# Graph attention in the joint pass: array strips by group and column half, the middle slot in 64-row tiles, logits turned ahead of the dashes

### What does this kernel compute?

```python
def _gat_layer(x, src, dst, W, a_src, a_dst, bias, concat):   # 4 heads, 3125 nodes
    h = (x @ W).reshape(N, H, C)
    al_s = jnp.einsum('nhc,hc->nh', h, a_src)
    al_d = jnp.einsum('nhc,hc->nh', h, a_dst)
    e = jax.nn.leaky_relu(al_s[src] + al_d[dst], NEG_SLOPE)
    m = jax.ops.segment_max(e, dst, num_segments=N)
    ex = jnp.exp(e - m[dst])
    denom = jax.ops.segment_sum(ex, dst, num_segments=N)
    alpha = ex / (denom[dst] + 1e-16)
    out = jax.ops.segment_sum(h[src] * alpha[:, :, None], dst, num_segments=N)
...
def softmax_kernel(data, proj, is_query):                     # the keys' half runs in the same pass
    data_dash = jnp.einsum('bhnd,md->bhnm', data_normalizer * data, proj)
    diag = jnp.sum(data * data, axis=-1, keepdims=True) * 0.5 * data_normalizer ** 2
    m = jnp.max(data_dash, axis=(-3, -2, -1), keepdims=True)  # keys
    return ratio * (jnp.exp(data_dash - diag - m) + EPS)
...
x = x + gnn(xn) + mix(xn);  x = x + ffn(layernorm(x))
```

### Which lines change?

- The columns of a gathered row are laid out as two halves of 385: 384 values and a one in each. The four strips of the array now hold (group, column half); the two PSUM banks hold the node halves. So each slot is read once in each strip of its group.
- The middle slots go by tiles of 64 rows and 32 columns: rows 0 to 63 of the array serve the first node half, 64 to 127 the second. A middle slot's edges are therefore placed by halves of 64 partitions.
- The logits of a set shrink from 2 x 128 to 192 columns; the step that takes the larger of two is gone. The last 64 columns are turned and spread by two 64 x 64 matmuls each, beside the 128 x 128 ones, and the column maximum reads 192 columns.
- The result is stored by four DMAs instead of one, the destination logits are loaded by four instead of one, and there are two denominators.
- TensorE turns the logits before the dashes, and VectorE reduces them before the dashes' maxima.

```diff
 def edge_turn(u):
-    pe.wait_ge(zmax_done, u + 1)
+    pe.wait_ge(z3_done, u + 1)
     if u:
         pe.wait_ge(shift_done, u)
-    pe.transpose(zbank[:, 0:P], zmax[:, :], keep["ident"][:, :]).then_inc(zt_full, 1)
+    z = wt[u % 2]
+    pe.transpose(zbank[:, 0:P], z[:, 0:P], keep["ident"][:, :])
+    for a in range(2):
+        o = slice(64 * a, 64 * a + 64)
+        mm = pe.matmul(zbank[o, P:ZW], z[o, P:ZW], keep["ident"][o, o], start=True, stop=True)
+    mm.then_inc(zt_full, 1)
...
 def edge_spread(u):
     pe.wait_ge(dg_done, u + 1)
-    pe.matmul(zbank[:, P:2 * P], ones[:, :], dg[:, :], start=True, stop=True).then_inc(mrow_full, 1)
+    pe.matmul(zbank[:, ZW:ZW + P], ones[:, :], dg[:, :], start=True, stop=True)
+    for a in range(2):
+        o = slice(64 * a, 64 * a + 64)
+        mm = pe.matmul(zbank[o, ZW + P:2 * ZW], ones[o, 0:64], dg[o, o], start=True, stop=True)
+    mm.then_inc(mrow_full, 1)
...
 def edge_sums(u):
-    for v in range(2):
-        for i, (a, n) in enumerate(HALF):
-            for j in range(4):
-                g, half = j // 2, j % 2
-                o = slice(QUAD * j, QUAD * j + QUAD)
-                mm = pe.matmul(num[i][o, 0:n], wt[u % 2][:, v, o], rows[:, place(u, 2 * (half + v) + g), a:a + n],
-                               start=(v == 0), stop=(v == 1), tile_position=(0, QUAD * j), skip_group_check=True)
+    w = wt[u % 2]
+    for half in range(2):
+        for j in range(4):
+            g, c = j // 2, j % 2
+            pe.matmul(num[half][QUAD * j:QUAD * j + QUAD, 0:HALFW], w[:, 2 * QUAD * half + QUAD * g:2 * QUAD * half + QUAD * g + QUAD],
+                      rows[:, place(u, 2 * half + g), HALFW * c:HALFW * c + HALFW], start=True, stop=False,
+                      tile_position=(0, QUAD * j), skip_group_check=True)
+    for j in range(4):
+        g, c = j // 2, j % 2
+        for half in range(2):
+            o = slice(64 * half, 64 * half + 64)
+            mm = pe.matmul(num[half][QUAD * j:QUAD * j + QUAD, 0:HALFW], w[o, P + QUAD * g:P + QUAD * g + QUAD],
+                           rows[o, place(u, 4 + g), HALFW * c:HALFW * c + HALFW], start=False, stop=True,
+                           tile_position=(64 * half, QUAD * j), skip_group_check=True)
     mm.then_inc(num_full, 1)
...
 # TensorE's loop
+    if quarter == 3 and 1 <= t <= NT:
+        spread_max(t - 1)
+    if w is not None:
+        edge_turn(w)
     if quarter < 3 and 1 <= t <= NT:
         dashes(t - 1, 2 * quarter)
-    if quarter == 3 and 1 <= t <= NT:
-        spread_max(t - 1)
     if quarter == 3 and t < NT:
         k_turns(t, 0)
         k_turns(t, 1)
-    if w is not None:
-        edge_turn(w)
     if u is not None:
         edge_sums(u)
...
 # VectorE's loop
+    if nx is not None:
+        column_max(nx)
     if quarter < 3 and 1 <= t <= NT:
         maxima(t - 1, 2 * quarter)
     if quarter == 3 and t < NT:
         k_low(t, 0)
         k_low(t, 1)
-    if nx is not None:
-        column_max(nx)
...
 def store(u):
     sp.wait_ge(out_done, 2 * u + 2)
-    sp.dma_start(dram["agg1"][u * P:(u + 1) * P, :], outb[:, :]).then_inc(stored, 16)
+    for g in range(2):
+        for c in range(2):
+            j = 2 * g + c
+            sp.dma_start(dram["agg1"][u * P + 2 * QUAD * g:u * P + 2 * QUAD * g + 2 * QUAD, 384 * c:384 * c + 384]
+                         .rearrange("(a n) f -> n a f", a=2),
+                         outb[QUAD * j:QUAD * j + QUAD, :].rearrange("n (a f) -> n a f", a=2)).then_inc(stored, 16)
```

More of the change, by code:

```diff
@@ L30 @@
 TW = 32
-TROW1 = D + 1 + 2 * GH
+HALFW = D // 2 + 1
+AL1 = 2 * HALFW
+TROW1 = AL1 + 2 * GH
 TROW2 = D + 3
@@ L345, in phase_q @@
     AT = 4
-    DST = slice(D + 1 + GH, TROW1)
+    GT = P // SG
+    DST = slice(AL1 + GH, TROW1)
     HALF = ((0, 384), (384, 384))
@@ L456, in _ @@
                 sp.wait_ge(xt_out[b], 32 * ((NT - b + XB - 1) // XB))
-            sp.wait_ge(alt_out, 16 * ((NT + AT - 1) // AT))
+            sp.wait_ge(alt_out, 32 * ((NT + AT - 1) // AT))
             sp.wait_ge(q_out[0], 32 * (NT - NT // 2))
@@ L463, in _ @@
             for b in range(XN):
-                pool.memset(xn[b][:, D:D + 1], 1.0).then_inc(ones_set, 1)
+                pool.memset(xn[b][:, 0:AL1].rearrange("p (a c) -> p a c", a=2)[:, :, HALFW - 1:HALFW], 1.0).then_inc(ones_set, 1)
             def rstd_of(t):
@@ L514, in al_copy @@
                     act.wait_ge(alt_full, t - XN + 1)
-                act.activation(xn[t % XN][:, D + 1:], src, ACT.Copy).then_inc(al_done, 1)
+                act.activation(xn[t % XN][:, AL1:], src, ACT.Copy).then_inc(al_done, 1)
             def alt_copy(c):
@@ L568, in normed @@
                     dve.wait_ge(xt_full, 2 * (t - XN) + 2)
-                dve.tensor_scalar(xn[t % XN][:, 0:D], x[t % 3][:, :], mv[:, 0:1], rstd[:, 0:1],
+                dve.tensor_scalar(xn[t % XN][:, 0:AL1].rearrange("p (a c) -> p a c", a=2)[:, :, 0:D // 2],
+                                  x[t % 3][:, :].rearrange("p (a c) -> p a c", a=2), mv[:, 0:1], rstd[:, 0:1],
                                   ALU.subtract, ALU.mult).then_inc(xn_done, 1)
@@ L747, in mix_keys @@
     FIRST = 2 * P - SG
-    HALF = ((0, 384), (384, D + 1 - 384))
+    GT = P // SG
+    ZW = 6 * QUAD
     XW = 6 * VW
@@ L778, in mix_keys @@
             e, ef = s.sb2("e", [24, 2, P], I32), s.sb("ef", [24, 2, P])
-            offs, mid = s.sb("offs", [P, 24]), s.sb("mid", [P, SG])
+            offs, mid = s.sb("offs", [P, 24]), s.sb("mid", [P, 3, SH])
             rel, far = s.sb2("rel", [P, 24]), s.sb("far", [P, 24])
             pick = [s.sb(f"pick{b}", [P, 24], I32) for b in range(3)]
-            pen, ald = s.sb("pen", [P, 4, 4, 2, SH]), s.sb2("ald", [P, 4 * P])
-            wt, zmax = s.sb2("wt", [P, 2, P]), s.sb("zmax", [P, P])
-            mcol, dg, den, rden = s.sb("mcol", [P, 1]), s.sb("dg", [P, P]), s.sb("den", [P, 1]), s.sb("rden", [P, 1])
+            pen, ald = s.sb("pen", [P, 24, SH]), s.sb2("ald", [P, 3, GT, QUAD])
+            wt = s.sb2("wt", [P, ZW])
+            mcol, dg, den, rden = s.sb("mcol", [P, 1]), s.sb("dg", [P, P]), s.sb("den", [P, 2]), s.sb("rden", [P, 2])
             outb = s.sb("outb", [P, D])
@@ L801, in mix_keys @@
         blk = s.block()
+        PARTS = ((0, 0, 0, P), (1, 1, 0, P), (2, 0, 0, P // 2), (2, 1, P // 2, P // 2))
         def place(u, i):
@@ L849, in load_ald @@
                         sp.wait_ge(z2_done, 4 * (t - 1))
-                    sp.dma_start(ald[t % 2][:, :], dram["ald_sets"][t, :].partition_broadcast(P)).then_inc(ald_in[t % 2], 16)
+                    for c, half, a, n in PARTS:
+                        sp.dma_start(ald[t % 2][a:a + n, c, :, :].rearrange("p g n -> p (g n)"),
+                                     dram["ald_sets"][half, t * GT:(t + 1) * GT, :].rearrange("g n -> (g n)").partition_broadcast(n)).then_inc(ald_in[t % 2], 16)
                 def store(u):
                     sp.wait_ge(out_done, 2 * u + 2)
-                    sp.dma_start(dram["agg1"][u * P:(u + 1) * P, :], outb[:, :]).then_inc(stored, 16)
+                    for g in range(2):
[4 more added lines that the diff above has]
+                                         outb[QUAD * j:QUAD * j + QUAD, :].rearrange("n (a f) -> n a f", a=2)).then_inc(stored, 16)
                 load_xt(0)
@@ L867, in _ @@
                     sp.dma_start(offs[:, :], io["group_offsets"].partition_broadcast(P)).then_inc(c_in, 16)
-                    sp.dma_start(mid[:, :], io["group_mid"].partition_broadcast(P)).then_inc(c_in, 16)
+                    for c, half, a, n in PARTS:
+                        sp.dma_start(mid[a:a + n, c, :], io["group_mid"][half * SH:half * SH + SH].partition_broadcast(n)).then_inc(c_in, 16)
                 for t in range(NT + 2):
@@ L883, in _ @@
                     store(SETS - 1)
-                    sp.wait_ge(stored, 16 * SETS)
+                    sp.wait_ge(stored, 64 * SETS)
                 sp.wait_ge(eps_done, 6)
@@ L943, in result @@
                     if u:
-                        act.wait_ge(stored, 16 * u)
+                        act.wait_ge(stored, 64 * u)
                     for i in range(2):
-                        act.activation(outb[:, 384 * i:384 * i + 384], num[i][:, 0:384], ACT.Copy, scale=rden[:, 0:1]).then_inc(out_done, 1)
+                        act.activation(outb[:, 384 * i:384 * i + 384], num[i][:, 0:384], ACT.Copy, scale=rden[:, i:i + 1]).then_inc(out_done, 1)
                 def k_copy(t, c):
@@ L1131, in indices @@
                     if t == 0:
-                        dve.wait_ge(c_in, 48)
+                        dve.wait_ge(c_in, 96)
                     dve.wait_ge(ids_full, t + 1)
                     if t >= 2:
-                        dve.wait_ge(other_done, 2 * (t - 1))
+                        dve.wait_ge(other_done, 3 * (t - 1))
                     src = cx[:, 0:24].rearrange("p (s g c) -> p s c g", s=4, g=2)
@@ L1154, in penalty @@
                     if t:
[L1155 to L1159, removed]
```

(57 more changed lines are left out.)

33 lines of the change are left out of this document (16 added, 17 removed).

### What did one profiled run look like?

The page is one execution under the profiler, slowest core; times in us unless marked ns, Lnnn a source line. Parts: engine busy times, 40 slices in busy tenths (PEclk is TensorE's granted clock), DMA queues, the critical chain, the costliest instruction groups (busy, mean ns, idle before and its releaser), DMA issues. The chain is left out here.

```text
span 4192.5 us, 64817 instructions
## 1 busy us (share of the span) xinstructions
PE 3398.2 (81%) x22058; PEld 2661.3 (63%) x22059; DVE 1965.8 (47%) x4590; ACT 1091.0 (26%) x2387; POOL 1478.6 (35%) x1496
## 2 busy tenths in 40 slices
PE   5973898898888959999899984888888888569950
PEld 5862666666666648888799983545445454349950
DVE  6742655555555634444322223444445444453347
ACT  1321333333333323333311111222222121223321
POOL 1213565555565500000000005454555544123346
PEclk8986999999999979999899996899999998669975
DMA  5864777767777554444566638677777775637667
GB/s 199 303 220 157 226 225 225 235 209 222 225 220 221 181 161 129 147 125 135 144 77 80 79 53 290 217 261 231 262 228 256 241 247 186 217 120 239 238 219 258
DMA packets 279157, 828.66 MB, mean 198 GB/s; under 512 B 82510, under 2 KB 95409, under 8 KB 271318
## 3 DMA queue, kind: packets, MB, share of 16 engines
q1 hardware_dynamic: 182230, 408.38, 32.9%
q0 software_dynamic: 96640, 416.68, 31.7%
HBM read 699.01 MB, written 187.08 MB: 211 GB/s over the span
## 5 line engine op out<-in xcount | busy, mean ns | idle before, releaser
L918 POOL DMA_INDIRECT k_rows<-tab,k_pick x576 | 582.1, 1011 | 426.4 <-PE k_num L1358 251.8
L2106 POOL DMA_INDIRECT m_rows<-tab,m_e x500 | 486.3, 973 | 497.4 <-PE m_out L2409 317.2
L1358 PE MATMUL k_num<-k_rows,k_wt 128*32 128x384 f32 (+1 forms) x3200 | 345.6, 493 | 52.1 <-issue 50.5
L2389 PE MATMUL m_pj<-m_w,m_at 128*128 128x384 f32 x600 | 246.5, 569 | 22.3 <-DVE m_x L2201 15.5
L2409 PE MATMUL m_out<-m_rows,m_wt 128*32 128x384 f32 x2000 | 241.0, 506 | 26.2 <-issue 26.1
L142 PE MATMUL g_prod<-g_w_hi,g_h_h 128*128 128x384 f32 x768 | 258.7, 337 | 0.0
L144 PE MATMUL g_prod<-g_w_hi,g_h_l 128*128 128x384 f32 x768 | 256.8, 334 | 0.0
L143 PE MATMUL g_prod<-g_w_lo,g_h_h 128*128 128x384 f32 x768 | 256.6, 334 | 0.0
L1358 PEld LDWEIGHTS k_num<-k_rows,k_wt 128*32 128x32 f32 x3200 | 109.9, 110 | 224.5 <-issue 208.5
L1536 DVE TENSOR_TENSOR f_a_l<-f_turn,f_a_h 128x384 fp32r<-128x384 f32 x200 | 110.4, 552 | 277.9 <-ACT f_a_h L1508 277.5
L2181 DVE TENSOR_REDUCE m_mx<-m_dash 128x2 f32<-128x512 f32 x150 | 103.0, 687 | 288.7 <-remote 233.3
(11 more groups left out here) (362 smaller groups left out, 7494.4 us busy)
## 6 DMA issues: line engine op xcount, KB each, us to landing
agg<-k_outb SPq DMA_DIRECT2D x100, 384.0 KB
f_a_in<-agg SPq DMA_DIRECT2D x100, 384.0 KB, 6.3
h<-f_e SPq DMA_DIRECT2D x25, 1024.0 KB, 4.4
g_h<-h SPq DMA_DIRECT2D x25, 1024.0 KB, 13.3
ys<-e_y SPq DMA_DIRECT2D x56, 384.0 KB, 3.2
tab<-q_xn SPq DMA_DIRECT2D x25, 388.5 KB, 6.9
tab<-g_row SPq DMA_DIRECT2D x25, 385.5 KB, 5.5
m_own<-tab SPq DMA_DIRECT2D x25, 385.5 KB
```

Source lines behind the costliest of these rows:

```text
L918: pool.indirect_dma_start(rows[:, place(u, n), :], None, dram["tab1"], at, bounds_check=bound, oob_is_err=False).then_inc(rows_in[i], 16)
L1358: mm = pe.matmul(num[i][o, 0:n], wt[u % 2][:, v, o], rows[:, place(u, 2 * (half + v) + g), a:a + n], start=(v == 0), stop=(v == 1), tile_p ...
L2106: pool.indirect_dma_start(rows[:, place(h, c) + k, :], None, tab, bass.IndirectOffsetOnAxis(ap=e[h % 4][:, 0, k * SLOTS + c:k * SLOTS + c ...
L2389: mm = pe.matmul(pj[:, 0:384], at[:, k, :], w[:, k, 384 * c:384 * c + 384], start=(k == 0), stop=(k == KC - 1))
```

### What were the times without the change?

| | |
|---|---|
| time, median of 3 | 4193.96 us |
| profiled execution, own time | 4194.27 us |
| its span | 4192.5 us, 64817 instructions |
| TensorE matmul busy | 3398.2 us (81%), 22058 instructions |
| TensorE weight load busy | 2661.3 us (63%) |
| VectorE busy | 1965.8 us (47%) |
| ScalarE busy | 1091.0 us (26%) |
| GpSimd busy | 1478.6 us (35%) |
| granted TensorE clock, mean | 0.896 |
| DMA packets | 279157, 828.66 MB |

### What was expected?

TensorE was taken to set the pace where the change acts. Its work falling by 0.2 us plus 0.3 us from the order gave 0.5 us over 100 sets, 50 us: 4194 - 50 = 4144 us, range 4100 to 4192.

### What happened to the run time?

New time over old: 1.0051, so slower.

The changed kernel takes 4213.13 us (median of 31 runs, 4192.75 to 4236.13) against 4193.72 us before (31 runs beside it): a ratio of 1.0051, 95% interval 1.0038 to 1.0063. It is slower by half a per cent, 20 us; 4144 us was forecast. The ratio is an estimate from all runs of both kernels, so it need not be the quotient of the two medians (1.0046). The profiled execution took 4212.33 us.

What follows compares the result with a forecast made beforehand.

Steps and rivals of the forecast that it cites:

- The sums: TensorE's sums: 16 records become 64-row tiles on eight parts of the array; if all eight overlap, 0.5 us saved per set.
- The turn and the spread: On TensorE, each gains four small records, estimated at 0.15 us each, 0.3 us lost per set.
- The order: Turn before dashes, reduction before their maxima: of 0.45 us TensorE waiting per set around the spread, 0.3 us returned.
- The rival named for slower: Small tiles overlap only four; sums stay 2.7 us, extra records cost 0.4 us a set, ending at 4234 us; slower 0.08.

### Why was the prediction wrong?

It forecast 4144 us as a sum of three terms on TensorE over 100 sets: 0.5 us a set saved in the sums by tiles of 64 rows, 0.3 us lost in the turn and the spread, and 0.3 us of waiting returned by the new order. The kernel took 4213 us, 0.5% more than before and 69 us more than forecast.

**The main cause: the four small records of the turn (two 64 x 64 matmuls that turn the last 64 columns of a set's logits) cost about 31 us, while 80 us of gains that were counted at full length were hardly paid in time.** Without the small turn, and with the column maximum narrowed and held above -50, the kernel took 4182.88 us, 0.5% less than the kernel before; with the records put back and their result unread it was 0.25% above it. The difference of 0.75% is the cost of the four records. The gains were timed too, each by a kernel that lacks it: the tiles of the sums were worth 2 us and the order 4 us in the changed kernel, each with some 12 us of uncertainty, and the order alone on the kernel before 9 us. The step that failed is thus that a microsecond taken from TensorE, or a wait taken away, is a microsecond of the kernel.

- **The sums: right in mechanism and nearly in size, but not paid in time.** Eight 64-row tiles were to overlap and save 0.5 us a set. In the trace sixteen such records pass in 0.80 us, and a set's sums take 2.23 us instead of 2.73; over the pass the steps inside the sums shrank by 46 us. But with the middle slots put back at full height, 45 us more in the sums, the kernel was at 1.0056 of the kernel before, against 1.0051 for the change. The clock took part of it: with full height the pass spent 71.7 us at half rate, with the 64-row tiles 122.9 us (143.4 in a second execution), and the products, untouched by the change, took 352.3 us instead of 334.9. Over the runs the mean clock was 0.8978 and 0.8893. By an estimate from these two and the time, that is some 70 us more at half rate in the whole execution, and half of it, 35 us, is the most that it can have cost.
- **The turn and the spread: the term that was mis-sized.** They were put at 0.15 us more each, 0.3 us a set together, from rows of 128 x 128 records alone. At full clock the median small turn is 263 ns from its first record to the next work (7, 100, 7 and 149 ns between starts), the small spread the same. The full spread ahead of it grew as well, from 323 to 418 ns, since its second record is followed after 205 ns instead of 110. The turn and the spread took 1.15 us a set instead of 0.58 by these medians, 0.57 us more; and the sums' full-height records wait 417 ns instead of 303 where the 64-row tiles begin. Both steps of about 0.1 us stand where the tile shape changes. By the Trainium skill, TensorEngine Tiling (Array Packing), Key Properties, changing the tiling mode drains the engine; the steps here agree, and the change put two more such switches into the spread and one into the sums. With the stalls, the waits behind them and the lower clock, turn and spread took 156.0 us in the pass instead of 65.1. These 91 us are more than the sums and the wait ahead of the spread gave together (46 and 40 us).
- **The order: the wait went, the time did not.** The wait ahead of the spread fell from 32.6 to 0.4 us between 500 and 1300 us, as forecast, but waits of the contexts for VectorE rose from 5.2 to 20.3 us between 400 and 1460 us. The order alone on the kernel before measured 0.9979 (0.9957 to 1.0001), and the change in the old order 1.006, the same as in the new. Of the 30 us that were counted for it some 9 show, if any.
- **The clock: not in the sum at all.** In the windows of the kernel before it stood at 0.97, and no term of the sum was for a change of it. From 400 to 1460 us it was 0.95 in the changed kernel. Over the runs the mean clock is 0.889 for the changed kernel, 0.893 for the kernel before, 0.898 with full-height middle slots and 0.884 without the small spread. The Trainium skill, TensorE: Matmul & The Clock Gate, says in "What's actually happening" that "the default state is throttled, and activity releases the throttle"; the order of the changed kernel, the one at full height and the one without the small spread agrees, for the less time TensorE spent in turn, spread and sums, the lower its clock. It is no rule for all kernels here: the kernel before spent 494 us in these parts, less than the changed one with its 498 us, at a higher clock, and the kernel without the small turn 443 us at 0.887. Of the 25 falls of the clock in the changed kernel's pass 21 came in or behind sums in which a record was followed only after 0.55 us or more, though only 43 of the 100 sets have such sums. Nor does the clock decide alone: the kernel without the small turn had 116 us at half rate, about as the changed one, and still gained 1%.
- **The rival named for slower, tiles that overlap only four at a time, was not what happened**; the kernel was slower with the overlap working.

What stays open is why the small turn's time counts in full (31 us in the runs, 262 ns a set or 26 us in the trace at full clock), while the 41 us of the small spread and the 45 us of the sums cost so little. What the profiles show is that the stalls inside the sums fell. Steps of 0.55 us and more between two records of a set's sums, at full clock, number 89 in the kernel before, 94 in the changed kernel, 100 with the small turn unread and 51 without it; but without it 40 instead of 14 stand inside turn and spread, so a part has only moved. The third quarter of a node tile went from 10.97 us in the changed kernel to 9.80 without the small turn, 0.8 us of that in the sums and 0.4 us in turn and spread. The stalls stand in the middle of a run of matmuls with no wait between them. GpSimd's gather queue moves 73 to 79 packets a microsecond in them, but 57 to 62 in the rest of the sums too, and 43 on the mean of 500 to 1300 us, in the kernel before and the changed one; that is a coincidence in time, and no run took the gathers away. Nor did a run take away the four stores, or put the middle slots back at full height with the small turn gone, which would tell whether the tiles pay once the small turn does not stand in their way.

### What carries over to other kernels?

Count a switch of the array's tile shape as a cost of its own beside the columns: here about 0.1 us each, and four tiny records between two shapes took 0.26 us. In a loop where TensorE stalls now and then, do not book saved TensorE time at its full length: taking 45 us out of the sums or 41 us out of turn and spread moved the end by 2 us and by 6 us, neither of them clear of noise, while the granted clock fell. Time each part of a joint change alone; here one part, four small records, took back what all the others together were worth (0.75% against 0.5%).

### What did the runs show of the hardware?

- Eight tiles of 64 rows and 32 columns ran at once: starts 7 ns apart in groups of eight, and 301 ns from the last start of a group to the first of the next at 385 columns; four strips at full height have 303 ns there.
- Where the tile shape changed, the next start came about 0.1 us later: 205 ns instead of 110 behind the second record of the full spread, 417 ns instead of 303 behind the full-height records of the sums.
- Less time in TensorE's part of the work can come with a lower clock: half-rate time in the pass was 71.7, 122.9 and 160.4 us in three kernels whose turn, spread and sums together took 533.8, 498.2 and 483.7 us, and their mean clocks over the runs were 0.898, 0.889 and 0.884. The kernel before, with 493.8 us and 68.3 us at half rate, does not follow them.
- The changed kernel's sums, with no wait inside them, still lost 43 us in gaps between their records over the pass (51 us in the kernel before), nearly all of them in the third and fourth quarters of a node tile.
